# Joint pass of attention and edge aggregation: two banks for the turned query features, edge maxima turned later, edge sums behind the dashes

**Trace summary.** One profiled execution on the slowest core, in us unless ns is written; L12 is line 12 of the kernel. 1 busy time (PEld: TensorE's weight loads), 2 busy tenths in 40 slices (PEclk: granted clock), 3 DMA queues, 4 the chain that ended last, 5 costly groups with the idle time before them and its releaser, 6 DMA issues. The chain is left out here.

```text
span 3975.5 us, 62909 instructions
## 1 busy us (share of the span) xinstructions
PE 3282.7 (83%) x21812; PEld 2607.8 (66%) x21813; DVE 1939.0 (49%) x4487; ACT 1128.3 (28%) x2419; POOL 1533.0 (39%) x1514
## 2 busy tenths in 40 slices
PE   7966889889888879999899985888888888669950
PEld 7964666666666558899799984454555554459950
DVE  4843555555555645444422224555554544543347
ACT  2332333333333323333312212222222221313321
POOL 1334565665655500000000006655655553223347
PEclk9987999999999979999899996999989988569975
DMA  5646676777777555444566637676766663646777
GB/s 198 220 166 198 215 230 211 222 224 217 221 216 219 168 162 152 133 134 139 151 123 87 87 66 255 214 223 220 223 217 206 220 211 98 214 158 237 243 234 271
DMA packets 276411, 755.64 MB, mean 190 GB/s; under 512 B 86636, under 2 KB 99647, under 8 KB 272903
## 3 DMA queue, kind: packets, MB, share of 16 engines
q0 software_dynamic: 97216, 385.59, 32.2%
q1 hardware_dynamic: 178886, 366.15, 31.3%
HBM read 676.48 MB, written 167.42 MB: 212 GB/s over the span
## 5 line engine op out<-in xcount | busy, mean ns | idle before, releaser
L938 POOL DMA_INDIRECT k_rows<-tab,k_pick x576 | 584.7, 1015 | 421.7 <-PE k_num L1393 214.0
L2192 POOL DMA_INDIRECT m_rows<-tab,a_e x460 | 479.5, 1042 | 377.1 <-PE m_out L2537 207.0
L1393 PE MATMUL k_num<-k_rows,k_wt 128*32 128x385 f32 (+1 forms) x3200 | 341.1, 496 | 66.7 <-issue 49.0
L143 PE MATMUL g_prod<-g_w_hi,g_h_h 128*128 128x384 f32 x768 | 258.6, 337 | 11.2 <-DVE g_h_l L1803 11.2
L1393 PEld LDWEIGHTS k_num<-k_rows,k_wt 128*32 128x32 f32 x3200 | 108.3, 110 | 230.5 <-issue 198.0
L145 PE MATMUL g_prod<-g_w_hi,g_h_l 128*128 128x384 f32 x768 | 258.0, 336 | 0.0
L144 PE MATMUL g_prod<-g_w_lo,g_h_h 128*128 128x384 f32 x768 | 258.0, 336 | 0.0
L1655 PE MATMUL f_prod<-f_a_h,f_w_hi 128*128 128x512 f32 (+1 forms) x672 | 254.3, 378 | 2.0 <-DVE f_w_lo L1598 2.0
L1657 PE MATMUL f_prod<-f_a_h,f_w_lo 128*128 128x512 f32 (+1 forms) x672 | 246.9, 367 | 0.0
L1656 PE MATMUL f_prod<-f_a_l,f_w_hi 128*128 128x512 f32 (+1 forms) x672 | 246.7, 367 | 0.0
L2517 PE MATMUL m_pj<-a_w,m_at 128*128 128x384 f32 x600 | 233.5, 544 | 14.2 <-DVE m_x L2302 10.7
(11 more groups left out here) (372 smaller groups left out, 7611.8 us busy)
## 6 DMA issues: line engine op xcount, KB each, us to landing
agg<-k_outb SPq DMA_DIRECT2D x100, 384.0 KB
f_a_in<-agg SPq DMA_DIRECT2D x100, 384.0 KB, 7.4
g_h<-h SPq DMA_DIRECT2D x25, 1024.0 KB, 12.1
ys<-e_y SPq DMA_DIRECT2D x56, 384.0 KB
h<-f_e SPq DMA_DIRECT2D x16, 1024.0 KB, 5.1
tab<-q_xn SPq DMA_DIRECT2D x25, 388.5 KB, 5.5
tab<-g_row SPq DMA_DIRECT2D x25, 385.5 KB, 4.3
m_own<-tab SPq DMA_DIRECT2D x25, 385.5 KB
```

The lines of the kernel that those rows point to most:

```text
L143: pe.matmul(out, x_hi[k], w_hi[k], start=(k == 0), stop=False)
L938: pool.indirect_dma_start(rows[:, place(u, n), :], None, dram["tab1"], at, bounds_check=bound, oob_is_err=False).then_inc(rows_in[i], 16)
L1393: mm = pe.matmul(num[i][o, 0:n], wt[u % 2][:, v, o], rows[:, place(u, 2 * (half + v) + g), a:a + n], start=(v == 0), stop=(v == 1), tile_p ...
L2192: pool.indirect_dma_start(rows[:, place(h, c) + k, :], None, tab, at, bounds_check=bound, oob_is_err=False).then_inc(rows_in[h % 2], 16)
```

**Timings so far.**

- timed, median of 3: 3534.2 us
- profiled execution, span: 3975.5 us
- PE busy, whole span: 3282.7 us (83%)
- DVE / ACT / POOL busy, whole span: 1939.0 / 1128.3 / 1533.0 us
- window 2500 to 3340 us, inside the joint pass: PE / DVE / ACT / POOL busy: 689.87 / 427.81 / 201.37 / 489.41 of 840 us
- granted clock and DMA share in that window: 0.90, 0.68

**Reference program.**

```
q_prime = ratio * (exp(q @ proj.T - diag - rowmax) + 1e-4)      # dashes, maxima, exps
out = einsum(q_prime, context) / einsum(q_prime, k_sum)          # turns, heads_out, divide
res = x + out @ w_proj.T + b_proj                                # att_turns, project, residual
e = leaky_relu(al_s[src] + al_d[dst]); m = segment_max(e, dst)   # edge_logits, edge_maxima
ex = exp(e - m[dst])                                             # edge_shift, edge_exps
x2 = res + segment_sum(h[src] * ex, dst) / segment_sum(ex, dst)  # edge_sums, sums, result
```

**Modification.** The turned groups alternate between two banks; the bank of the edge maxima is given up and the even turn bank serves them. TensorE turns the edge maxima in group five instead of four, after ScalarE has copied group four out of the bank, and spreads the maxima after the second projection instead of ahead of it. VectorE takes the maxima in group five, makes the marks of tile t+2 and shifts the logits after that. The first two edge sums of a tile come after the dashes instead of ahead of them.

```diff
--- before.py
+++ after.py
@@ -2069,7 +2069,7 @@
         att, at = s.sb2("att", [P, D]), s.sb("at", [P, KC, P])
         x = [s.sb(f"x{i}", [P, D]) for i in range(XR)]
         bias, eps = s.sb("bias", [P, D]), s.sb("eps", [P, 1])
-        dash, turn = [s.bank(f"dash{i}") for i in range(2)], s.bank("turn")
+        dash, turn = [s.bank(f"dash{i}") for i in range(2)], [s.bank(f"turn{i}") for i in range(2)]
         num, pj = s.bank("num"), s.bank("pj")
         bias_in = s.sem("bias_in")
         ctx_in, diag_in, q_in, pj_in, w_in = held.ctx_in, held.diag_in, held.q_in, held.pj_in, held.w_in
@@ -2090,7 +2090,7 @@
             mcol, zs, zself, m2, dself, den, rden = (s.sb(n, [P, 1]) for n in ("mcol", "zs", "zself", "m2", "dself", "den", "rden"))
             wself = s.sb2("wself", [P, 1])
             acc = s.sb("acc", [P, D + 1])
-            zbank = s.bank("zbank")
+            zbank = turn[0]
             out_b = [s.bank(f"out{i}") for i in range(2)]
             ramp_in = s.sem("ramp_in")
             ald_in, own_in, rows_in = s.sem2("ald_in"), s.sem2("own_in"), keep["rows_in"][1]
@@ -2227,7 +2227,7 @@
                     act.wait_ge(turn_full, 6 * t + g + 1)
                     if t or g >= 2:
                         act.wait_ge(num_full, 6 * t + g - 1)
-                    act.activation(qpt[0][:, :], turn[:, :], ACT.Identity, bias=eps[:, 0:1]).then_inc(qpa_done, 1)
+                    act.activation(qpt[0][:, :], turn[0][:, :], ACT.Identity, bias=eps[:, 0:1]).then_inc(qpa_done, 1)
 
                 def att_turned(t, i):
                     if t and i == 0:
@@ -2292,7 +2292,7 @@
                     dve.wait_ge(turn_full, 6 * t + g + 1)
                     if t or g >= 2:
                         dve.wait_ge(num_full, 6 * t + g - 1)
-                    dve.tensor_scalar(qpt[1][:, :], turn[:, :], MIX_EPS, None, ALU.add).then_inc(qpd_done, 1)
+                    dve.tensor_scalar(qpt[1][:, :], turn[1][:, :], MIX_EPS, None, ALU.add).then_inc(qpd_done, 1)
 
                 def residual(t, c):
                     if c == 0:
@@ -2442,14 +2442,14 @@
                             residual(t - 1, 0)
                         if merged and t < NT and g == 3:
                             edge_logits(t)
-                        if merged and t < NT and g == 4:
-                            edge_maxima(t)
                         if merged and t >= 1 and g == 4:
                             sums(t - 1)
                         if merged and t < NT and g == 5:
-                            edge_shift(t)
+                            edge_maxima(t)
                         if merged and t + 2 < NT and g == 5:
                             marks(t + 2)
+                        if merged and t < NT and g == 5:
+                            edge_shift(t)
                     if t >= 1:
                         residual(t - 1, 1)
                     if merged and t >= 1:
@@ -2471,12 +2471,12 @@
 
                 def turns(t, g):
                     pe.wait_ge(exp_done, 12 * t + 2 * g + 2)
-                    if g % 2:
-                        pe.wait_ge(qpa_done, 3 * t + (g + 1) // 2)
-                    elif t or g:
-                        pe.wait_ge(qpd_done, 3 * t + g // 2)
+                    if t or g >= 2:
+                        pe.wait_ge((qpa_done, qpd_done)[g % 2], 3 * t + g // 2)
+                    if merged and t and g == 0:
+                        pe.wait_ge(shift_done, t)
                     for i in range(4):
-                        mm = pe.transpose(turn[:, i * P:(i + 1) * P], qp[:, 2 * g * M + i * P:2 * g * M + (i + 1) * P], keep["ident"][:, :])
+                        mm = pe.transpose(turn[g % 2][:, i * P:(i + 1) * P], qp[:, 2 * g * M + i * P:2 * g * M + (i + 1) * P], keep["ident"][:, :])
                     mm.then_inc(turn_full, 1)
 
                 def heads_out(t, g):
@@ -2519,8 +2519,7 @@
 
                 def edge_turn(h):
                     pe.wait_ge(zmax_done, h + 1)
-                    if h:
-                        pe.wait_ge(shift_done, h)
+                    pe.wait_ge(qpa_done, 3 * h + 3)
                     pe.transpose(zbank[:, 0:P], zmax[:, :], keep["ident"][:, :]).then_inc(zt_full, 1)
 
                 def edge_spread(h):
@@ -2544,23 +2543,23 @@
                     dashes(0, g)
                 for t in range(NT + 1):
                     for g in range(6):
+                        if t + 1 < NT and g % 2 == 0:
+                            dashes(t + 1, g)
                         if merged and t >= 1 and g == 0:
                             edge_sums(t - 1, 0)
                             edge_sums(t - 1, 1)
-                        if t + 1 < NT and g % 2 == 0:
-                            dashes(t + 1, g)
                         if t < NT:
                             turns(t, g)
                             if g:
                                 heads_out(t, g - 1)
                         if t >= 1 and g in (2, 3):
                             att_turns(t - 1, g - 2)
-                        if merged and t < NT and g == 4:
+                        if merged and t < NT and g == 5:
                             edge_turn(t)
+                        if t >= 1 and g in (4, 5):
+                            project(t - 1, g - 4)
                         if merged and t < NT and g == 5:
                             edge_spread(t)
-                        if t >= 1 and g in (4, 5):
-                            project(t - 1, g - 4)
                         if merged and t >= 1:
                             for c in SUMMED[g]:
                                 edge_sums(t - 1, c)
```

**Effect.** The kernel now needs 2.2% more time.

The changed kernel takes 3613.96 us (median) against 3533.89 us before: ratio 1.0222, 95% interval 1.0204 to 1.0239. It is slower by 80 us. One of the four executions of the changed kernel took 3900.95 us, at a granted clock of 0.79 against 0.92 in the other three, and ratio and interval leave it out; the other three took 3605.04 to 3614.70 us. The forecast was 3574 us, 3545 to 3602: the right direction, half the size.

What follows compares the result with a forecast made beforehand. TensorE's stream was taken to bound the joint pass. A gain of about 1.5 and a loss of 3.3 us a tile gave net 1.8 us over about 24 tiles, 43 us, lowered to 40: 3574 us, range 3545 to 3602.

Steps and rivals of the forecast that it cites:

- TensorE would stand 3.3 us a tile for the low part of q: Joint pass, ahead of the next dashes: TensorE waits for VectorE's last result of a tile, a loss of 3.3 us a tile.
- the edge sums no longer cover the wait: Between old head products and next dashes: with dashes first, TensorE stands idle about 2.4 us a tile.
- the shift of the logits moves behind the second projection: VectorE, end of a tile: later spread of maxima delays q low by about 1.1 us, against 0.2 us for TensorE.
- the two banks for the turned features would save 0.5 us a tile: Second turned group: starts at once, but only the transposes' own 0.5 to 0.6 us come out of the 2.0 us wait.
- the later turn of the edge maxima would save 1.0 us a tile: Turning edge maxima in group five removes TensorE's wait for VectorE's reduction, 1.0 us a tile on average.
- Net idle time was put at 1.8 us a tile: Joint pass: loss 3.3 less gain about 1.5 us a tile, 43 us over about 24 tiles, taken as 40 us.
- the claim that the loss is the idle time: Joint pass: the loss of 3.3 us a tile was counted from TensorE's idle time and delays of q low alone.
- a way to the other side: Middle of a tile: unassigned waits shrink, 2 us a tile come back, 3515 us; faster by over 0.2% had chance 0.12.

**Why the prediction had the right direction and half the size.**

The main cause of the 80 us: the changed kernel issues the next tile's dashes (the products that give the features of the linear attention before their exponential) ahead of the first two edge sums, and so leaves TensorE without work until VectorE has made the low part of q that the dashes need. With the edge sums put back ahead of the dashes and nothing else changed, the kernel took 3517.72 us instead of 3613.96; against the kernel before timed beside each that is 10 us below instead of 80 us above. Of the 80 us, 33 to 36 are net idle time and 44 to 47 are TensorE's clock, which falls to half at each stop: with four products without use in the gap, and the dashes no earlier, the kernel took 3569.86 us at a granted clock of 1.00, 33 us above the kernel before timed beside it.

- The prediction said that TensorE would stand 3.3 us a tile for the low part of q: 2.4 us because the edge sums no longer cover the wait, 1.1 us because the shift of the logits moves behind the second projection, less 0.2 us. It stood 3.09 us in every steady tile. With nothing but the dashes moved, in the kernel before, it stood 2.36 us, so 0.7 us comes from the later shift, against 1.1 - 0.2 = 0.9 forecast. The mechanism is right, and the sizes are close.
- It said that the two banks for the turned features would save 0.5 us a tile, because the head products behind the turns still need the same ScalarE copy. In a second trace of the kernel before, undisturbed, the wait of 0.87 us became one of 0.34 us at the head products: 0.53 us, right.
- It said that the later turn of the edge maxima would save 1.0 us a tile. In the undisturbed trace that wait is 0.65 us a tile (14.3 us in 22 tiles). The figure had been read from an execution drawn out to 3975.5 us, in which waits behind other engines were longer. This step was 0.35 us a tile too large.
- Net idle time was put at 1.8 us a tile, 40 us in all. Measured without the clock's part it is 31.0 us a tile with the filled gap less 29.1 us in the kernel before, 1.9 us, and 33 us in all. The total is below 1.9 us times 24: only 21 tiles in a row grow so, and the first and last tiles of the pass do not. That 1.8 comes so near to 1.9 is partly luck: the saving was put 0.3 us too high and the stop 0.2 us too long, and the two errors partly cancel.
- The step that failed is the claim that the loss is the idle time: nothing was counted for what a stop does to the products behind it. In one steady tile the granted clock was 1.00 during the stop of 3.1 us, then 0.50 for over 2.6 us, and the 32 edge products behind it took 4.49 us instead of 2.79; in the tiles on either side the dashes too ran at 0.50. Over three tiles in a row the changed kernel needs 33.0 us a tile and the one with the filled gap 31.0. This 2.0 us a tile is about as much as the net idle time, and it doubles the loss. That it is the clock and not the DMA traffic at that moment is shown by the filled gap: the dashes wait for the same result, the DMA share is 0.93 to 0.99, and the products are back at 2.80 us. The trace that the prediction was read from had the effect in it: behind three stops of 0.76 to 1.58 us within 5 us, twelve products of the projection took 5.93 us instead of 4.14, at a granted clock of 0.50 for most of that time.
- The Trainium skill, in TensorE: Matmul & The Clock Gate, section "HAM oscillation — how this bites in real kernels", tells of a kernel whose bursts of products start at half rate again and again because of the waits between them. The trace agrees: the granted clock is 0.50 at or behind the stops, and the first edge sums lasted 3.44 to 5.13 us in the steady tiles of the changed kernel, against 2.80 us in the kernel before.
- The prediction also named a way to the other side, 3515 us, if waits in the middle of a tile shrank because VectorE and ScalarE run ahead. It did not come: the stop of 3.09 us less the two savings of 0.65 and 0.53 us is 1.9 us, which is what a tile grew by with the gap filled, so nothing came back in the middle. What was a gain lies elsewhere in the change: with the edge sums first and the spread of the maxima ahead of the second projection, as in the kernel before, two banks and later maxima took the kernel to 3507.11 us, ratio 0.9935 (0.9919 to 0.9952).

**What to carry to other kernels.**

Before work that covers a wait is moved behind it, look at what the next operation needs and who makes it: here a weight load that already stood 0.6 us behind 2.8 us of other products said that the cover was used up. A new stop of TensorE of some microseconds is to be priced twice, once for its length and once for the products behind it, by their duration at either clock. And a change of several parts should be timed by part: two banks and later maxima were a gain of 0.65%, hidden under a reordering that cost some 90 us.

**What the runs showed of the hardware that was not expected.**

A stop of 3.09 us in a stream that was otherwise busy was enough for the granted clock to fall in every steady tile, but not always at the same point. In about one tile of three it was 1.00 during the whole stop and fell to 0.50 within 1.6 us after the products had resumed; in the others it fell within the stop (0.90 and 0.94 over two such stretches), and the first pair of dashes already took 0.58 us instead of 0.39. The first edge sums then took 4.5, 5.0 and 3.5 us, mostly in turn. With a stop of 2.36 us they took 4.49 and 2.80 us in turn, tile by tile. So the clock costs 2.0 us a tile at a stop of 3.09 us and 1.69 / 2 = 0.85 us at one of 2.36 us: more than in proportion. One tile read from a trace can show any of these values; what decides between them was not tried. A fp32 product of 128x384 with the identity as an operand went out as two instructions of about 0.34 us each (16 in 5.38 us, 8 in 2.80 us).
